# Two linear attentions merged into one stage with stacks loaded ahead, value loads split over two queues, and softmax loops written out

## What was changed

The two linear attentions become one stage of 16 steps; both output weights are loaded at its start, and its stacks have a life of their own (LinearStacks), so that the first three images are loaded from within the projection: queries by SyncE, keys by ScalarE, one load of each kind per unit u from the third step on. In the stage, queries stay with SyncE and keys with ScalarE. In the attention over rows, ScalarE issues half of the value loads of the third image on, one before each of eight exponentials. The loops of the softmax attentions are written out, and a counter that SyncE raised after each wait is dropped. The diff, cut:

```diff
 class Stacks:
-    def load_v(self, eng, scr_v, b):
-        for h in range(HEADS):
+    def load_v(self, eng, scr_v, b, heads=range(HEADS)):
+        for h in heads:
...
 def project(...)                                        # SyncE
                         sp.dma_start(dst.rearrange("a p n -> p a n"), PT[:, u, :, :]).then_inc(spilled[u], 16)
+                        if linear is not None and 0 <= ahead(n, u) < RING * len(PAIRS):   # ahead = 4 * (n - 2) + u
+                            image, pair = divmod(ahead(n, u), len(PAIRS))
+                            if pair == 0:
+                                for of in range(2):
+                                    sp.wait_ge(spilled[of], 16 * (image // 2 + 1))
+                            linear.load_query(sp, image, pair)
...                                                      # ScalarE, after each activation
+                            if pair == 0:
+                                for of in range(2, 4):
+                                    act.wait_ge(spilled[of], 16 * (image // 2 + 1))
+                            linear.load_key(act, image, pair)
...
 def attend(...)                                         # SyncE
                 def hold(sem, value):
                     sp.wait_ge(sem, value)
-                    sp.sem_inc(S["sp_steps"], 1)
                 def load_v(b):
                     if not (isinstance(b, int) and b == 0):
                         hold(S["v_loaded"], b * 256)
-                    stacks.load_v(sp, scr_v, b)
+                    stacks.load_v(sp, scr_v, b, range(HEADS if isinstance(b, int) and b < 2 else HEADS // 2))
...
-                    with sp.Fori(1, IMAGES - 2) as i:
+                    for i in range(1, IMAGES - 2):
                         step(i)
...                                                      # TensorE
-                with pe.Fori(0, (IMAGES - 2) // RING) as turn:
-                    for j in range(1, 1 + RING):
-                        step(turn * RING + j, j % RING)
+                for i in range(1, IMAGES - 1):
+                    step(i, i % RING)
...                                                      # ScalarE
+                def load_v(i, u):
+                    if u == 6:
+                        act.wait_ge(S["v_copied"], index(i, 4, 4))
+                        act.wait_ge(S["v_loaded"], index(i, 256, 512))
+                    if 6 <= u < 6 + HEADS // 2:
+                        stacks.load_v(act, scr_v, i + 2, [HEADS // 2 + u - 6])
-                def step(i, first=False):
+                def step(i, first=False, more=True):
                     for u in range(UNITS):
+                        if rows and more:
+                            load_v(i, u)
...                                                      # also ScalarE's, VectorE's and GpSimd's loops
-def attend_linear(nc, G, name, vt, scr_q, scr_k, wo, by_columns=False):
+class LinearStacks:                                      # q, k: rings of three images; a semaphore per slot
+    def load_query(self, eng, n, i):
+        self.load(eng, self.q, self.jobs[n // IMAGES][0], PAIRS[i][0], n, i).then_inc(self.q_stacked[n % RING], 16)
...
+def attend_linear(nc, G, name, jobs, stacks):            # STEPS = IMAGES * len(jobs)
             @block.sync
-                load_stack(sp, 0, 0)
-                sp.dma_start(WR[:], wo.rearrange("(k p) n -> p k n", p=P)).then_inc(S["w_loaded"], 16)
-                for b in range(1, IMAGES):
-                    if b >= RING:
-                        sp.wait_ge(S["st_done"], (b - RING + 1) * PAIRS_OF)
-                    for j in range(2):
-                        sp.wait_ge(S[("q_stacked", "k_stacked")[j]], per_stack * b)
-                        load_stack(sp, b, j)
+                for j, (_, wo, _) in enumerate(jobs):
+                    sp.dma_start(WR[:, j], wo.rearrange("(k p) n -> p k n", p=P)).then_inc(S["w_loaded"], 16)
+                for n in range(RING, STEPS):
+                    sp.wait_ge(S["st_done"], (n - RING + 1) * PAIRS_OF)
+                    for i in range(len(PAIRS)):
+                        stacks.load_query(sp, n, i)
             @block.tensor
-                pe.wait_ge(S["w_loaded"], 16)            # now before the first output projection
...
             @block.scalar
-                load_stack(act, 0, 1)
...                                                      # after the copy of each half of a context
+                        ahead = n + RING - 1
+                        if n and ahead < STEPS:
+                            if half == 0:
+                                act.wait_ge(S["st_done"], n * PAIRS_OF)
+                            for i in range(3 * half, 3 * half + 3):
+                                stacks.load_key(act, ahead, i)
...
-        attend_linear(nc, G, "a0", G["v0"], scr["q0"], scr["k0"], A["L0_conv_w_out0"], by_columns=True)
-        attend_linear(nc, G, "a1", G["U"], scr["q1"], scr["k1"], A["L0_conv_w_out1"])
+        attend_linear(nc, G, "a0", [(G["v0"], A["L0_conv_w_out0"], True), (G["U"], A["L0_conv_w_out1"], False)], linear)
```

More of the change, by code:

```diff
@@ L259, in load, with project @@
         eng.dma_start(dst, src).then_inc(self.stacked, 16)
-    def load_v(self, eng, scr_v, b):
-        for h in range(HEADS):
+    def load_v(self, eng, scr_v, b, heads=range(HEADS)):
+        for h in heads:
             src = scr_v[bass.ds(b * SEQ, SEQ), h * DH:(h + 1) * DH].rearrange("(g s) d -> s g d", s=DH)
             eng.dma_start(self.v_rows[(h % 8) * DH:(h % 8 + 1) * DH, b % 2, h // 8, :, :], src).then_inc(self.v_loaded, 16)
-def project(nc, G, name, jobs, scr_v=None, stacks=None):
+def project(nc, G, name, jobs, scr_v=None, stacks=None, linear=None):
     RT, QF, KF, ps = G["RT"], G["QF"], G["KF"], G["psum"]
@@ L306, in feat, with ahead @@
             return (QF, KF)[u // 2][:, u % 2, block * BLOCK:(block + 1) * BLOCK]
+        def ahead(n, u):
+            return 4 * (n - 2) + u
         def v_tiles(n, h):
@@ L377, in _ @@
                             act.activation(feat(u, n), ps[:, u, :], ACT.Copy).then_inc(f_ready, 1)
+                        if linear is not None and 0 <= ahead(n, u) < RING * len(PAIRS):
+                            image, pair = divmod(ahead(n, u), len(PAIRS))
+                            if pair == 0:
+                                for of in range(2, 4):
+                                    act.wait_ge(spilled[of], 16 * (image // 2 + 1))
+                            linear.load_key(act, image, pair)
                     if not bias:
@@ L471, in attend @@
                  "inv_ready", "cn_ready", "cn_turned", "ct_ready", "out_done", "x_ready", "setup", "biased",
-                 "permuted", "stats", "sp_steps"]
+                 "permuted", "stats"]
         S = {n: ph.sem(n) for n in names}
@@ L572, in _ @@
                     step(IMAGES - 1, stacks=False, ahead=False)
[L573 to L577, removed]
             @block.tensor
@@ L774, in _ @@
                 step(0, first=True)
-                with act.Fori(1, IMAGES) as i:
-                    step(i)
+                for i in range(1, IMAGES):
+                    step(i, more=i < IMAGES - 2)
                 copy_context(IMAGES - 1, 1)
@@ L874, in _ @@
                     dve.wait_ge(S["biased"], 1)
-                with dve.Fori(1, IMAGES - 2) as i:
+                for i in range(1, IMAGES - 2):
                     step(i)
@@ L914, in _ @@
                     last.then_inc(S["biased"], 1)
-                with pool.Fori(1, IMAGES) as b:
+                for b in range(1, IMAGES):
                     for quad in range(4):
@@ L919, in _, with __init__, load_key, load @@
                         copy_v(b, quad)
-def attend_linear(nc, G, name, vt, scr_q, scr_k, wo, by_columns=False):
+class LinearStacks:
+    def __init__(self, nc, name, jobs):
+        self.jobs, self.phase = jobs, Phase(nc, name)
+        self.q = self.phase.sbuf("q_stack", [P, RING, HEADS, SEQ], BF16)
+        self.k = self.phase.sbuf("k_stack", [P, RING, HEADS, SEQ], BF16)
+        self.q_stacked, self.k_stacked = ([self.phase.sem(f"{s}_stacked{r}") for r in range(RING)] for s in "qk")
+    def load_query(self, eng, n, i):
+        self.load(eng, self.q, self.jobs[n // IMAGES][0], PAIRS[i][0], n, i).then_inc(self.q_stacked[n % RING], 16)
+    def load_key(self, eng, n, i):
+        self.load(eng, self.k, self.jobs[n // IMAGES][1], PAIRS[i][1], n, i).then_inc(self.k_stacked[n % RING], 16)
+    def load(self, eng, stack, scr, part, n, i):
+        r = slice(i, i + len(PAIRS) * (DH - 1) + 1, len(PAIRS))
+        src = scr[part, :, bass.ds(n % IMAGES * SEQ, SEQ)].rearrange("(h c) t -> c h t", c=DH)
+        return eng.dma_start(stack[r, n % RING, :, :], src)
+def attend_linear(nc, G, name, jobs, stacks):
     X, ps, masks = G["X"], G["psum"], G["mask"]
-    RING = 3
     PAIRS_OF = HEADS // 2
     HALF = HEADS // 2
+    STEPS = IMAGES * len(jobs)
+    QS, KS = stacks.q, stacks.k
```

(110 more changed lines are left out.)

## What the kernel has to compute

```python
def _self_attention(x, w_qkv, w_out, heads):        # linear: no softmax
    q, k, v = split(x @ w_qkv)
    dots = einsum('bhie,bhje->bhij', q, k) * d ** (-0.5)
    out = einsum('bhij,bhje->bhie', dots, v)
    return out @ w_out
def _L0_conv_ref(x, ...):
    oh = _self_attention(columns of x, w_qkv0, w_out0, 16)
    ow = _self_attention(rows of x, w_qkv1, w_out1, 16)
    return oh + ow
...
x = x + _L0_conv_ref(_gn(x), ...)      # the two linear attentions
x = x + _L1_conv_ref(_gn(x), ...)      # softmax, relative positions ("rel")
t = t + _L2_attn_ref(_ln_t(t), ...)    # softmax, Q.reshape(B*H, S, D): "rows"
t = t + _L2_ffn_ref(_ln_t(t), ...)     # one expert of 8
t = t + _L3_attn_ref(_ln_t(t), ...)    # softmax ("heads")
t = t + _L3_ffn_ref(_ln_t(t), ...)     # four experts of 8
```

## The kernel as it stood

| what | us |
|---|---|
| median of 3 runs (2011.16 to 2016.09) | 2012.91 |
| profiled execution: its own time, and its span | 2002.96, 2001.2 |
| VectorE's 128 masks of the linear attentions, start of the first to start of the last | 134.7 to 290.6 |
| window 725 to 850, in the attention over rows: TensorE waits for placed maxima, 4 times | 18.1 |
| same window: weight loads of the scores wait for issue, 5 times, the longest | 4.5, 3.8 |
| same window: SyncE waits for maxima (all that it waited for) | 9.3 |
| window 1175 to 1300, in the attention over heads: SyncE waits for maxima, and for scores | 19.1, 5.9 |

### One profiled run, no edit

The page is one execution under the profiler, slowest core; times in us unless marked ns, Lnnn a source line. Parts: engine busy times, 40 slices in busy tenths (PEclk is TensorE's granted clock), DMA queues, the critical chain, the costliest instruction groups (busy, mean ns, idle before and its releaser), DMA issues. The chain is left out here.

```text
span 2001.2 us, 38541 instructions
## 1 busy us (share of the span) xinstructions
PE 1553.0 (78%) x13148; PEld 1207.4 (60%) x13148; DVE 1270.7 (63%) x2435; ACT 778.5 (39%) x1652; POOL 787.2 (39%) x956
## 2 busy tenths in 40 slices
PE   5958577649998587781295889939996999999990
PEld 3536464527775254551053546517886999999990
DVE  4846457566665665558225777585674777777776
ACT  2311012315453143351032246622115777777770
POOL 1531112360001531002332350016885887878770
PEclk8969688869999788796697979968998999999995
DMA  2465543354312733309322443014116666666545
GB/s 94 161 172 165 144 124 105 118 172 122 101 43 75 192 78 74 76 8 345 119 69 78 145 122 96 28 40 146 60 65 227 211 237 212 235 208 239 207 153 210
DMA packets 286763, 274.00 MB, mean 137 GB/s; under 512 B 59033, under 2 KB 263676, under 8 KB 280958
## 3 DMA queue, kind: packets, MB, share of 16 engines
q1 hardware_dynamic: 260535, 229.35, 36.9%
q10 hardware_dynamic: 17376, 21.31, 3.4%
q0 software_dynamic: 8688, 21.16, 2.9%
HBM read 194.74 MB, written 79.35 MB: 137 GB/s over the span
## 5 line engine op out<-in xcount | busy, mean ns | idle before, releaser
L799 DVE TENSOR_REDUCE a_maxima<-psum 128x2 f32<-128x512 f32 x384 | 257.5, 687 | 151.5 <-PE psum L590 87.3
L770 ACT ACTIVATE a_probs<-psum 128x512 f32<-128x512 f32 x384 | 224.7, 598 | 260.3 <-PE psum L612 168.9
L97 PE MATMUL psum<-e_x_split,e_up_split 128*128 128x256 f32 x2340 | 311.7, 282 | 7.6 <-DVE e_x_split L1766 7.6
L97 PEld LDWEIGHTS psum<-e_x_split,e_up_split 128*128 128x128 f32 x2340 | 292.6, 189 | 8.0 <-DVE e_x_split L1766 8.0
L1810 POOL TENSOR_TENSOR e_up_split<-e_up_raw,e_up_split 128x512 fp32r<-128x512 f32 x195 | 252.7, 1297 | 88.9 <-ACT e_up_split L1732 87.1
L1702 PE MATMUL psum<-e_down_split,e_hidden_split 128*128 128x256 f32 x1170 | 173.5, 284 | 0.4 <-DVE e_hidden_split L1792 0.4
L1702 PEld LDWEIGHTS psum<-e_down_split,e_hidden_split 128*128 128x128 f32 x1170 | 152.5, 188 | 0.6 <-DVE e_hidden_split L1792 0.6
L590 PE MATMUL psum<-s_k_stack,s_q_stack 96*128 96x256 bf16 x512 | 121.2, 292 | 40.4 <-DMA a_rel_stack<-scr_r 28.7
L1787 DVE TENSOR_TENSOR psum<-psum,e_silu 128x256 f32<-128x256 f32 x195 | 83.7, 429 | 107.5 <-ACT e_silu L1753 107.4
L1771 DVE TENSOR_TENSOR e_down_split<-e_down_raw,e_down_split 128x256 fp32r<-128x256 f32 x195 | 145.8, 748 | 0.0
L1052 DVE TENSOR_TENSOR a_products<-psum,mask 128x512 f32<-128x512 f32 x128 | 82.7, 685 | 75.0 <-PE psum L985 74.9
(11 more groups left out here) (247 smaller groups left out, 3170.7 us busy)
## 6 DMA issues: line engine op xcount, KB each, us to landing
e_up_raw<-in_w_ffn SPq DMA_DIRECT2D x39, 1280.0 KB, 7.2
e_down_raw<-in_w_ffn SPq DMA_DIRECT2D x39, 640.0 KB, 4.2
scr_q<-p_parts SPq DMA_DIRECT2D x40, 384.0 KB, 2.7
scr_k<-p_parts SPq DMA_DIRECT2D x40, 384.0 KB, 2.8
a_q_stack<-scr_q SPq DMA_DIRECT2D x96, 128.0 KB, 3.0
s_q_stack<-scr_q SPq DMA_DIRECT2D x96, 128.0 KB, 2.6
s_k_stack<-scr_k SPq DMA_DIRECT2D x96, 128.0 KB, 2.7
a_k_stack<-scr_k SPq DMA_DIRECT2D x84, 128.0 KB, 3.0
```

The costliest lines, as they stand in the source:

```text
L97: last = eng.matmul(out, lhs(a, k), rhs(b, k), start=i == 0, stop=i == len(terms) - 1)
L770: act.activation(PB[:, u % PR], st_bank(u), ACT.Exp, scale=0.25).then_inc(S["probs"], 1)
L799: dve.tensor_reduce(MX[:, u // 8, :, u % 8], s_bank(u), AX.X, ALU.max).then_inc(S["s_used"], 1)
```

## Measured

Run time went down by 3.1%.

The changed kernel took 1948.5 us (median of 4 runs, 1943.32 to 1951.02) against 2012.18 us before (2011.16 to 2016.09): a ratio of 0.9686, 95% interval 0.9661 to 0.9712, so 63.7 us less. The profiled executions differ by a little less, 2001.2 against 1948.5 us of span, 52.7 us; where the gain lies is read from these two, and the other 11 us are in no trace.

A forecast was written before the change was run, and what follows sets the result against it. The prediction held that the linear attentions are limited by what feeds the arithmetic, and that TensorE waits for SyncE's issues over rows. Gains of 57 - 4 + 20 + 6 = 79 us gave 1934 us, range 1908 to 1962.

The forecast's parts named there:

- The linear stage: Linear attentions: one merged stage, three images loaded ahead and two issuing queues save about 57 us, earlier first mask included.
- the pace of 6.7 us per image: Linear attentions: expected time per image, 107 us for sixteen, in place of 156 from first to last mask.
- two empty starts: Linear attentions before: TensorE stands 28.5 us behind output weights and 21.1 us behind stack loads.
- Loads against spills in the projection: Projection: the added loads compete with its spills, so 4 us of the gain are taken back.
- The split over rows: Attention over rows: eight value loads moved to ScalarE shorten SyncE's chain by 4.9 us an image; 20 us net.
- A feared price: Attention over rows: eight issues of 0.6 us between ScalarE's exponentials cost about 1 us per image.
- Loops: Three softmax stages: written-out loops lose the restart of TensorE's sequencer, some 4 us a stage; 6 us taken in all.
- The way to the other side: Projection and softmax stages: starved spills and instruction-fetch stalls cost over 80 us, giving about 2020 us; slower had chance 0.04.

## Looking back

### Why the prediction was right in its number and wrong in its terms

The forecast was 1934 us, a gain of 79 us, in a range of 1908 to 1962; 1948.5 us were measured, a gain of 63.7 us. The direction and the range held. The terms did not hold as written, and that the sum still fell into the range is in part luck: the linear stage together with the projection gave 36 us less than forecast, and written-out loops made up for 16 of these. The main cause of the measured gain is the attention over rows: it gave 37.3 of the 52.7 us between the two traces. There SyncE's chain of issues, from an image's value loads to the placed maxima for which TensorE waits, took 17.1 to 19.1 us an image before and 9.6 to 11.5 us after. Both the split of the value loads and the written-out loops shorten it, and each taken away alone costs the kernel 24 or 22 us.

- **The linear stage: 57 us forecast, 4 of them taken back in the projection; 17 us came.** The step that failed is the pace of 6.7 us per image. It started from a misreading: the 27 instructions that VectorE ran in 25 us of the steady stretch before were 24 masks and 3 additions, so an image of eight masks took 8.3 us there (25 us over 24 masks, times 8) and not 7.4. And it counted how many loads the two queues can issue, not when ScalarE's program comes to them: the second half of an image's keys is issued behind the copy of a context in the image just before, and TensorE waited 21.4 us for keys. From first to last mask the merged stage took 141.6 us, 8.9 us per image (141.6 us over 127 masks, times 8). With nothing changed but the keys being asked for two images ahead, the same span took 116.3 us, 7.3 us per image, and the kernel 1924.8 us. So the time of issue withheld some 25 us, and without that loss the pace is still slower than forecast. Of the 25 us, 15 are TensorE's busy time for the same 1620 matmuls, which fell from 109.8 to 95.1 us while the mean granted clock of the stage rose from 0.85 to 0.97. Of the two empty starts only the second went: the waits for output weights, 28.5 us, are absent after, but at the start of the stage TensorE stands 14.7 us where it had stood 16.9, as the projection in front of it ends later.

- **Loads against spills in the projection: 4 us forecast, 8 us measured.** The projection ended at 128.0 in place of 119.9 us; VectorE's waits for spills rose from 5.0 to 25.7 us. The empty start shrank by 10.7 us, so the first mask came 2.6 us sooner and not 8. Whether the loads hold up the spills on their way or in SyncE's program, which now issues both, no run separates.

- **The split over rows: 20 us forecast, and its size was right.** With the split undone alone the kernel took 1972.65 us, 24 us more, and 19.0 of these lie between the stage's first and last value product. A feared price was mis-sized: an issue on ScalarE was taken at 0.6 us, and its median is 0.31 us. The gain of the stage, from the split and the loops together, is larger than the waits that vanish. TensorE's waits for maxima and for the loop fell by 18 us (22.0 to 4.2), and its busy time for the same 2677 matmuls fell from 154.0 to 138.4 us, as the mean granted clock rose from 0.88 to 0.99; these two make 33 of the 37 us. Just after a wait of 5.5 us a pair of score products was seen to take 0.61 us, against 0.38 before the wait.

- **Loops: 6 us forecast for three stages, 22 us measured** with the loops put back, and with them a counter that SyncE raises after each wait (1970.96 us). The term was mis-sized because it held only the restart of TensorE's sequencer, some 4 us, and for that it was right: with loops 3.6 to 3.8 us, without them none. It left out SyncE's own chain over rows: with all loads still on SyncE, the written-out kernel has a chain of 14.3 to 15.3 us in place of 17.1 to 19.1. Sixteen value loads took 8.4 to 9.0 us in the middle images in place of 9.3 to 11.7, and gaps between groups of issues are gone: from the last value load to the first stack load of an image 0.1 us, where 1.0 us stood before. That this is SyncE's loop, and not the counter or the loop of another engine, is argued from the chain; no run wrote out SyncE's loop alone. Where TensorE is busy throughout, with relative positions, the loops gave nothing, as forecast in kind.

- **The way to the other side**, starved spills together with stalls on instruction fetch worth over 80 us, did not come: the spills cost 8 us, and the written-out stages became faster or stayed as they were.

On queues, the Trainium skill (DMA: Bandwidth & Descriptors, section "Issuing engines are not separate DMA queues") says that transfers started by different engines run on the same 16 DMA engines, and that starting them on several saves only the issuing time, "which is usually small relative to the DMA itself". The traces fit the first half: in the linear stage with all stack loads issued by SyncE one queue moved up to 195 GB/s, and with the keys on ScalarE and asked for two images ahead two moved 208 to 213. The second half does not hold here: twelve loads of 128 KB are 1.57 MB, which at 210 GB/s is 7.5 us, and twelve issues of 0.61 to 0.64 us are as long.

### What to carry to other kernels

A second issuing queue gives more only if the program of the engine that owns it comes to the loads early enough: check, for each load, what the engine does just before it and how long before its use that is, and issue as soon as the slot is free. Where a sequencer's chain of issues sets the pace, count its gaps and its loop as well as its transfers; moving half of them and writing out its loop were worth about the same here. A wait removed from TensorE can be worth more than its length when the granted clock was low around it: over rows 18 us of waits went, and 15.6 us of busy time with them, at a clock of 0.99 in place of 0.88. And before a pace is read off a count of instructions, check which kinds are in the count.

### What the runs showed that was not expected

- In the linear stage with the keys asked for two images ahead, two queues held 208 to 213 GB/s at a DMA share of 1.10 to 1.23, and a load of 128 KB then took 4.6 to 5.0 us from issue to landing, against 3.0 us on the one queue of the kernel before. The stage was still the fastest of all, since the loads had been asked for early.
- The issue of one value load took ScalarE 0.31 us where SyncE needed 0.48 us for each (3.81 us for eight).
- The effects of the split and of the loops over rows nearly add up, 16.6 and 18.3 us alone and 37.3 together, though both act on the same chain.
